# Down projection of a shared expert's last 48 hidden units with full 128-row tiles instead of 64-row tiles, and two PSUM banks given other owners

## The chip, the cores and the metric

The kernel runs on one NeuronCore of a Trainium2 chip. The metric is the device time of one execution in microseconds (us). Before the change the median of three runs is 128.36 us (128.35 to 128.98).

Five engines work side by side, each through its own instruction stream in order: PE (TensorE, matmuls; its weight loads are shown apart as PEld), DVE (VectorE), ACT (ScalarE), POOL (GpSimd) and SP (SyncE, here only for DMA). They wait for one another by semaphores. Matmul results go to PSUM, which has 8 banks of 512 float32 columns by 128 partitions; all 8 are in use.

## The reference

The input x is 16 sequences of 256 tokens with 128 features. After a layer norm it goes through an attention-like block and through a mixture of experts, and both are added to x:

```
xn = layernorm(x)
# attention, per sequence
w   = exp(tanh((xn @ W + b) @ xn.T * decay)), zero on the diagonal   # decay[s,t] = 1/(|s-t|+1e-7)
att = (w / (rowsum(w) + 1e-7)) @ xn
# 8 routed experts, hidden size 176, the best 2 of sigmoid(xn @ gate_w.T) + bias
routed = sum over the 2 experts of relu(score * xn @ w_up.T)^2 @ w_down.T          # bf16 operands
# shared expert, hidden size 176 = 128 + 48, float32
shared = relu(xn @ shared_w_up.T)^2 @ shared_w_down.T
out = x + att + routed + shared
```

The change is about the last 48 of the shared expert's 176 hidden units ("the rest").

## The kernel before

The work goes in 8 chunks of 2 sequences, which is 4 tiles of 128 tokens (512 tokens). A chunk passes through a software pipeline three rounds deep, written out by hand: in round k the PE does the first part of chunk k (transposes of xn, gate logits and rest, projection, dots), the middle of chunk k-1 (attention times xn, shared expert up, routed experts up) and the down projections of chunk k-2. What sets the order is each engine's instruction order in the code and the semaphores; nothing is planned by a scheduler.

The steps that the prediction speaks of:

- `rest(c)` (line 618) computes gate logits (8) and the rest's hidden units (48) for both sequences of the chunk at once: the 64-column weight `restT` is used twice, once for each sequence, and the two results lie in partitions 0 to 63 and 64 to 127 of the bank `small`. So the rest's hidden values of sequence h (tiles 2h and 2h+1) sit in partitions 64h to 64h+63 of `rest_hidden`, 256 tokens along the free axis.
- `shared_down(c)` (lines 685 to 701) opens the output of a chunk. Line 697 multiplies the rest: four matmuls whose contraction runs over 64 rows, upper half and lower half of the array in turn, 128 output columns each. Line 700 multiplies the 128 main hidden units: four matmuls over all 128 rows, 128 columns each. Both in float32. A float32 matmul stands in the trace as two records, so line 697 has 8 records and line 700 has 8.
- `down_tile(c, t)` (line 708) adds the routed experts, 11 bf16 matmuls for each tile of 128 tokens. It needs `hiddenT`, which SP's DMA queue transposes from `hidden` (line 177).
- `finish(c)` on DVE (line 534) adds PSUM and `resid` into `final`, and SP stores it (line 186). The last chunk is finished and stored in two halves (`finish_last`, `store_last`, lines 526 and 181).
- `dots(c, q)` (line 641) writes the products of sequence q into one bank, `dots`, for both sequences; the DVE takes it by `weigh(c, q)` (line 489), and the second dots wait for that.
- `up_tile(c, t)` (line 681) and `gate(c, t)` (line 498): the routed experts' up projection into the three banks `h_ps`, and the DVE's pass that empties them. One waits for the other.

PSUM banks before: `h_ps` 3, `dots` 1, `small` 1, `side` 1, `out_ps` 2 (two tiles of 128 columns in each, half of each bank). In the last chunk the output lies in `small` and `dots` instead.

Of the kernel before, what the change touches and what calls it, by code (L numbers as in the profile page):

```python
# [5 lines left out]
ALU = mybir.AluOpType  # L6
# [6 lines left out]
P = 128  # L13
D = 128
S = 256
E = 8
HID = 176
TAIL = HID - P
NH = E * HID
KT = NH // P  # L20
Q = 2
TILES = 4
CH = TILES * P
# [2 lines left out]


W_AT, REST_AT, B_AT, EB_AT, EARLY = 0, D, D + 64, D + 65, D + 65 + E
SUP_AT, SDOWN_AT, STAIL_AT, LATE = 0, P, P + D, P + D + D


def moe_attention_kernel(nc, x, early, late, up, down, out):
    NCH = x.shape[0]

    with ExitStack() as ctx:
        def sb(name, shape, dt=F32):
            return ctx.enter_context(nc.sbuf_tensor(name, shape, dt))

        def ps(name, shape, dt=F32):
            return ctx.enter_context(nc.psum_tensor(name, shape, dt))  # L40

        def sem(name):
            return ctx.enter_context(nc.semaphore(name))

        early_sb = sb("early_sb", [P, EARLY])
        late_sb = sb("late_sb", [P, LATE])
# [7 lines left out]
        ebias = early_sb[:, EB_AT:EB_AT + E]  # L54
        supT = late_sb[:, SUP_AT:SUP_AT + P]
        sdown_main = late_sb[:, SDOWN_AT:SDOWN_AT + D]
        sdown_tail = late_sb[:, STAIL_AT:STAIL_AT + D]

        ident = sb("ident", [P, P])
        dist_i = sb("dist_i", [P, 3 * P], I32)  # L60
# [19 lines left out]
        resid = sb("resid", [P, 2, TILES, D])  # L80
        final = sb("final", [P, NCH, TILES, D])
# [15 lines left out]
        rest_hidden = sb("rest_hidden", [P, 4, S])  # L97

        h_ps = ps("h_ps", [P, 3 * CH])
        dots_ps = ps("dots", [P, CH])  # L100
        small = ps("small", [P, CH])
        side = ps("side", [P, CH])
        out_ps = ps("out_ps", [P, 2 * CH])

        x_loaded = [sem(f"x_loaded{c}") for c in range(NCH)]
        early_loaded, late_loaded = sem("early_loaded"), sem("late_loaded")
# [14 lines left out]
        proj_made, proj_taken = sem("proj_made"), sem("proj_taken")  # L121
        dots_made, dots_taken = sem("dots_made"), sem("dots_taken")
# [7 lines left out]
        out_made, final_ready, stored = sem("out_made"), sem("final_ready"), sem("stored")  # L130
# [5 lines left out]
        def wait(engine, s, value):  # L136
            if value > 0:
                engine.wait_ge(s, value)
# [7 lines left out]
        LAST = NCH - 1  # L146

        def shared_bank(c):
            if c == 0:
                return out_ps[:, 0:CH]  # L150
            return (small if c == LAST else side)[:, :]

        def dots_bank(c, q):
            return out_ps[:, CH:2 * CH] if c == 0 and q == 1 else dots_ps[:, :]

        def out_bank(c, h):
            if c < LAST:
                return out_ps[:, h * CH:h * CH + 2 * P]
            return (dots_ps if h else small)[:, 0:2 * P]

        def out_at(c, t):
            return out_bank(c, t // 2)[:, (t % 2) * P:(t % 2 + 1) * P]

        def hT_count(c):
            return 16 * (c // 2 + 1)
# [3 lines left out]
        @block.sync  # L169
        def _(sp):  # L170
            def load_x(c):
                sp.dma_start(x_sb[:, c, :, :].rearrange("p t d -> p (t d)"), x[c, :, :]).then_inc(x_loaded[c], 16)

            def turn(c, t):
                sp.wait_ge(squared, TILES * c + t + 1)
                wait(sp, out_made, TILES * (c - 2) + t + 1)
                sp.dma_start_transpose(hiddenT[:, c % 2, t, :, :], hidden[:, t, :]).then_inc(hT_loaded[c % 2][t], 16)

            def store_last(h):
                sp.wait_ge(final_ready, LAST + h + 1)  # L180
                sp.dma_start(out[LAST, :, 2 * h * D:(2 * h + 2) * D],
                             final[:, LAST, 2 * h:2 * h + 2, :].rearrange("p t d -> p (t d)")).then_inc(stored, 16)

            def store(c):
                sp.wait_ge(final_ready, c + 1)
                sp.dma_start(out[c, :, :], final[:, c, :, :].rearrange("p t d -> p (t d)")).then_inc(stored, 16)

            sp.dma_start(x_sb[:, 0, 0:2, :].rearrange("p t d -> p (t d)"), x[0, :, 0:2 * D]).then_inc(x_loaded[0], 16)
            load_x(1)
            sp.dma_start(late_sb[:, :], late).then_inc(late_loaded, 16)  # L190
            for c in range(2, NCH):
                load_x(c)
            for k in range(1, NCH):
                turn(k - 1, 0)
                turn(k - 1, 1)
                turn(k - 1, 2)
                if k >= 2:
                    store(k - 2)
                turn(k - 1, 3)
            for t in range(TILES):  # L200
                turn(LAST, t)
            store(LAST - 1)
            store_last(0)
            store_last(1)
            sp.wait_ge(stored, 16 * (NCH + 1))

# [98 lines left out]
        def _(act):  # L305
# [43 lines left out]
            def relu_shared(c):  # L349
                act.wait_ge(sup_made, c + 1)  # L350
                wait(act, sup_squared, c - 1)
                a.activation(srelu[:, c % 2, :], shared_bank(c), ACT.Relu).then_inc(sup_taken, 1)  # L352
# [50 lines left out]
        def _(dve):  # L403
            v = nc.vector
# [114 lines left out]
                        op0=ALU.mult, op1=ALU.add)  # L519
                last.then_inc(attn_taken, 1)  # L520

            def finish_last(h):
                dve.wait_ge(out_made, TILES * LAST + 2 * h + 2)
                dve.wait_ge(attn_taken, NCH)
                dve.wait_ge(first_resid, NCH)
                v.tensor_tensor(final[:, LAST, 2 * h:2 * h + 2, :],
                                out_bank(LAST, h).rearrange("p (t d) -> p t d", t=2),
                                resid[:, LAST % 2, 2 * h:2 * h + 2, :], ALU.add).then_inc(final_ready, 1)

            def finish(c):  # L530
                dve.wait_ge(out_made, TILES * (c + 1))
                dve.wait_ge(attn_taken, c + 1)
                dve.wait_ge(first_resid, c + 1)
                v.tensor_tensor(final[:, c, :, :].rearrange("p (h t) d -> p h (t d)", h=2),
                                out_ps[:, :].rearrange("p (h n) -> p h n", h=2)[:, :, 0:2 * P],
                                resid[:, c % 2, :, :].rearrange("p (h t) d -> p h (t d)", h=2), ALU.add
                                ).then_inc(final_ready, 1)

            set_constants()
            decay_distance()  # L540
# [6 lines left out]
            for k in range(0, NCH):  # L547
                f, c, o, g = k, k - 1, k - 2, k + 1
# [42 lines left out]
            attend(LAST)  # L591
            gate(LAST, 3)
            finish(LAST - 1)
            finish_last(0)
            finish_last(1)

        @block.tensor
        def _(pe):
            t_ = nc.tensor
# [34 lines left out]

            def dots(c, q):
                pe.wait_ge(proj_taken, c + 1)
                if c > 0 or q == 0:
                    wait(pe, dots_taken, Q * c + q)
                for k in range(2):
                    at = q * S + k * P  # L640
                    last = t_.matmul(dots_bank(c, q)[:, k * S:(k + 1) * S], xnT[:, c % 4, at:at + P],  # L641
                                     projT[:, c % 2, q * S:(q + 1) * S], start=True, stop=True)
                last.then_inc(dots_made, 1)
# [41 lines left out]
            def shared_down(c):  # L685
                pe.wait_ge(rest_squared, c + 1)
                pe.wait_ge(sup_squared, c + 1)
                if c < LAST:
                    wait(pe, final_ready, c)
                    wait(pe, dots_taken, Q if c == 0 else 0)  # L690
                else:
                    pe.wait_ge(dots_taken, Q * (c + 1))
                    pe.wait_ge(proj_taken, c + 1)
                for i in range(2):
                    for h in range(2):
                        rows = slice(64 * h, 64 * h + 64)
                        t_.matmul(out_at(c, 2 * h + i), rest_hidden[rows, c % 4, i * P:(i + 1) * P],  # L697
                                  sdown_tail[rows, :], start=(i == 0), stop=False, skip_group_check=True)
                for t in range(TILES):
                    t_.matmul(out_at(c, t), shidden[:, c % 2, t * P:(t + 1) * P], sdown_main,  # L700
                              start=False, stop=False, skip_group_check=True)

            def down_tile(c, t):
                if c == 0 and t == 0:
                    pe.wait_ge(down_cast, 1)
                pe.wait_ge(hT_loaded[c % 2][t], hT_count(c))
                for j in range(KT):
                    last = t_.matmul(out_at(c, t), hiddenT[:, c % 2, t, j, :], downT[:, j, :],  # L708
                                     start=False, stop=(j == KT - 1), skip_group_check=True)
                last.then_inc(out_made, 1)  # L710
# [17 lines left out]
            for k in range(1, NCH):  # L728
                f, c, o = k, k - 1, k - 2
# [28 lines left out]
            c, o = LAST, LAST - 1  # L758
# [9 lines left out]
            for t in range(1, TILES):  # L768
                down_tile(o, t)
            shared_down(c)  # L770
            for t in range(TILES):
                down_tile(c, t)


# [42 lines left out]
```

## Time and profile before

| | |
|---|---|
| median of 3 runs | 128.36 us |
| the profiled execution, its own time | 128.68 us |
| its span, first to last instruction | 126.9 us |
| PE busy (matmuls) | 115.0 us, 91% |
| DVE busy | 105.8 us, 83% |
| ACT busy | 87.4 us, 69% |
| POOL busy | 64.8 us, 51% |
| granted TensorE clock | 0.999 of 2.4 GHz |
| share of PE in the chain that ended last | 71% |
| of it line 697 / line 700 | 3.6% / 6.0% |

A matmul record begins when it starts to stream its columns and lasts until its last result is out, so that records of a dense stream overlap: what one costs is the distance from its start to the next start, not its length. Where the text says "from start to start" it means this.

### The profile page before, as it was taken

The numbers are of one execution on the slowest core, as the hardware profiler recorded it, in microseconds if no ns is written. First come the engines' busy times: TensorE is split into PE (matmuls) and PEld (weight loads), VectorE is DVE, ScalarE is ACT, GpSimd is POOL, SyncE is SP. The second block draws the span as 40 slices with busy tenths as digits, with TensorE's granted clock in tenths as the row PEclk, the third lists the DMA queues.
The fourth block names the chain that finished last, engine by engine and source line by source line (L and its number), as shares of the span: only waits on it lengthen the run. The fifth ranks groups of instructions, "written<-read, shape, count | busy, mean of one in ns | idle before, by whom it ended". The sixth has DMA issues, their size and how long they took to land.

```text
span 126.9 us, 2706 instructions
## 1 busy us (share of the span) xinstructions
PE 115.0 (91%) x904; PEld 84.3 (66%) x904; DVE 105.8 (83%) x319; ACT 87.4 (69%) x122; POOL 64.8 (51%) x105
## 2 busy tenths in 40 slices
PE   3978686789999999999999999999999999999951
PEld 3955355348757784878668784877587857667951
DVE  5785994999898979997999799997998598959511
ACT  1217659598769776997499766976697669986400
POOL 4339719993794269516971499238943403250000
PEclk9999999999999999999999999999999999999999
DMA  4998000976194667479955977573957494869991
GB/s 88 395 403 323 3 0 0 178 139 120 35 179 80 157 119 141 86 167 83 181 114 114 130 156 142 102 177 71 128 119 176 87 142 86 187 125 191 144 229 62
DMA packets 49261, 17.64 MB, mean 139 GB/s; under 512 B 46432, under 2 KB 47200, under 8 KB 49248
## 3 DMA queue, kind: packets, MB, share of 16 engines
q1 hardware_dynamic: 48672, 15.80, 62.1%
q10 hardware_dynamic: 576, 1.68, 3.6%
q8 instruction: 7, 0.11, 0.4%
q14 instruction: 6, 0.05, 0.2%
HBM read 3.84 MB, written 2.10 MB: 47 GB/s over the span
## 4 chain that ended last, share of the span: by engine, by line
PE 71%; DVE 9%; POOL 8%; issue 4%; ACT 3%; DMA 3%; POOLq 0%; DVEq 0%
PE h_ps L681 13%; PE out_ps L708 11%; PE side L658 9%; PE dots L641 8%; PE out_ps L700 6%; DVE gated L498 5%; PE small L633 4%; PE out_ps L715 4%; PE side L670 4%; PE out_ps L697 4%; PE small L618 3%; DMA hiddenT<-hidden 3%; PE small L610 3%; POOL xn L233 2%; ACT hidden L366 1%
## 5 line engine op out<-in xcount | busy, mean ns | idle before, releaser
L498 DVE SCALAR_TENSOR_TENSOR gated<-h_ps,gates 128x1408 bf16<-128x1408 f32 x32 | 51.7, 1616 | 7.2 <-PE h_ps L681 7.1
L366 ACT ACTIVATE hidden<-gated 128x1408 bf16<-128x1408 bf16 x32 | 44.0, 1377 | 9.5 <-DVE gated L498 9.5
L681 PE MATMUL h_ps<-upT,xnTb 128*128 128x512 bf16 (+1 forms) x96 | 24.3, 362 | 1.9 <-DVE gated L498 1.9
L708 PEld LDWEIGHTS out_ps<-downT,hiddenT 128*128 128x128 bf16 x308 | 19.4, 98 | 4.4
L233 POOL TENSOR_SCALAR xn<-x_sb,meanvar,rstd 128x128 f32<-128x128 f32 x28 | 21.9, 796 | 0.6
L708 PE MATMUL out_ps<-downT,hiddenT 128*128 128x128 bf16 x308 | 21.4, 219 | 0.0
L251 POOL TENSOR_SCALAR_AFFINE_SELECT probs<-probs 128x256 f32<-128x256 f32 x16 | 6.5, 408 | 29.1 <-ACT probs L347 29.1
L641 PE MATMUL dots<-projT,xnT 128*128 128x256 f32 x60 | 16.4, 395 | 1.4 <-ACT projT L338 1.4
L658 PE MATMUL side<-xn,probs 128*128 128x129 f32 x128 | 17.0, 275 | 0.1
L658 PEld LDWEIGHTS side<-xn,probs 128*128 128x128 f32 x128 | 15.9, 191 | 1.7 <-POOL probs L251 0.5
L641 PEld LDWEIGHTS dots<-projT,xnT 128*128 128x128 f32 x60 | 10.2, 189 | 7.8 <-ACT projT L338 7.0
L681 PEld LDWEIGHTS h_ps<-upT,xnTb 128*128 128x128 bf16 x96 | 8.3, 98 | 9.7 <-DVE gated L498 3.9
L257 POOL TENSOR_TENSOR shidden<-srelu 128x512 f32<-128x512 f32 x8 | 8.3, 1039 | 5.9 <-ACT srelu L352 5.8
L489 DVE TENSOR_TENSOR weighted<-dots,decay 128x512 f32<-128x512 f32 x15 | 10.3, 686 | 0.8 <-PE dots L641 0.8
L342 ACT ACTIVATE weighted<-weighted 128x512 f32<-128x512 f32 x16 | 10.0, 625 | 1.1 <-DVE weighted L489 0.9
L347 ACT ACTIVATE probs<-weighted 128x512 f32<-128x512 f32 x16 | 10.1, 630 | 0.5
L338 ACT ACTIVATE projT<-small,early_sb 128x512 f32<-128x512 f32 x7 | 4.8, 687 | 6.3 <-PE small L633 6.3
L228 POOL TENSOR_TENSOR rstd<-var_eps,minus_half 128x4 f32<-128x4 f32 x8 | 8.3, 1041 | 0.7
L321 ACT ACTIVATE xnT<-small 128x512 f32<-128x512 f32 x8 | 4.7, 583 | 5.7 <-PE small L610 5.7
L700 PE MATMUL out_ps<-late_sb,shidden 128*128 128x128 f32 x56 | 8.1, 288 | 0.0
L358 ACT ACTIVATE scaled<-side,rownorm 128x128 f32<-128x128 f32 x16 | 5.0, 362 | 4.3 <-DVE rownorm L511 4.3
L633 PE MATMUL small<-xnT,early_sb 128*128 128x512 f32 x14 | 7.5, 616 | 0.0
(86 smaller groups left out, 164.2 us busy)
## 6 DMA issues: line engine op xcount, KB each, us to landing
x_sb<-in_x SPq DMA_DIRECT2D x7, 256.0 KB, 7.8
out_y<-final SPq DMA_DIRECT2D x7, 256.0 KB, 2.6
up_raw<-in_up ACTq DMA_DIRECT2D x1, 704.0 KB, 5.5
down_raw<-in_down ACTq DMA_DIRECT2D x1, 704.0 KB, 7.5
hiddenT<-hidden SPq DMA_TRANSPOSE x32, 3.6
out_y<-final SPq DMA_DIRECT2D x2, 128.0 KB, 1.9
late_sb<-in_late SPq DMA_DIRECT2D x1, 192.0 KB, 6.4
x_sb<-in_x ACTq DMA_DIRECT2D x1, 128.0 KB, 2.5
```

What stands on the lines that cost most here:

```text
L233: g.tensor_scalar(xn[:, c, t, 0:D], x_sb[:, c, t, :], meanvar[:, c % 2, t, 0:1], rstd[:, c % 2, t:t + 1], ALU.subtract, ALU.mult).then_inc ...
L342: a.activation(weighted[:, c % 2, q, :], weighted[:, c % 2, q, :], ACT.Tanh).then_inc(tanh_done, 1)
L347: a.activation(probs[:, c % 2, q, :], weighted[:, c % 2, q, :], ACT.Exp).then_inc(exp_done, 1)
L366: a.activation(hidden[:, t, :], gated[:, t, :], ACT.Square).then_inc(squared, 1)
L489: v.tensor_tensor(weighted[:, c % 2, q, :], dots_bank(c, q), decay[:, :], ALU.mult).then_inc(dots_taken, 1)
L498: v.scalar_tensor_tensor(out=gated[:, t, :].rearrange("p (e h) -> p e h", e=E), in0=h_ps[:, 0:NH].rearrange("p (e h) -> p e h", e=E), scal ...
L633: t_.matmul(proj_bank(c)[:, :], W_sb, xnT[:, c % 4, :], start=True, stop=True).then_inc(proj_made, 1)
L641: last = t_.matmul(dots_bank(c, q)[:, k * S:(k + 1) * S], xnT[:, c % 4, at:at + P], projT[:, c % 2, q * S:(q + 1) * S], start=True, stop=True)
L658: last = t_.matmul(side[:, t * (D + 1):(t + 1) * (D + 1)], probs[:, c % 2, q, k * S + t * P:k * S + (t + 1) * P], xn[:, c, 2 * q + k, 0:D ...
L681: last = t_.matmul(h_ps[:, at:to], xnTb[:, c % 4, t * P:(t + 1) * P], upT[:, at:to], start=True, stop=True)
L700: t_.matmul(out_at(c, t), shidden[:, c % 2, t * P:(t + 1) * P], sdown_main, start=False, stop=False, skip_group_check=True)
L708: last = t_.matmul(out_at(c, t), hiddenT[:, c % 2, t, j, :], downT[:, j, :], start=False, stop=(j == KT - 1), skip_group_check=True)
```

## The change

The two 64-row halves of the rest are no longer two groups of matmuls. `sdown_tail` (48 rows of weights, present twice, in the upper and in the lower half of the partitions, 128 columns) becomes `sdown_rest`, a block-diagonal array of 128 rows and 256 columns: the upper half of the rows holds the weights in columns 0 to 127, the lower half in columns 128 to 255, and zeros elsewhere. One matmul over all 128 rows with 256 columns then gives tile i and tile 2+i together. Two such matmuls stand where four stood. The array `late` grows from 384 to 512 columns.

The output of a chunk is now one bank (`out_ps`, four tiles side by side); `dots` has two banks, one for each sequence, and the waits follow. In the last chunk the output lies in the two `dots` banks: tiles 0 and 2 in one, 1 and 3 in the other; so the routed down projection takes the tiles in the order 0, 2, 1, 3, and the two last stores take tiles 0 and 2, then 1 and 3, each in two pieces of 128 columns (512 bytes) instead of one of 256 (1,024 bytes).

```diff
-SUP_AT, SDOWN_AT, STAIL_AT, LATE = 0, P, P + D, P + D + D
+SUP_AT, SDOWN_AT, STAIL_AT, LATE = 0, P, P + D, P + D + 2 * D
...
-        sdown_tail = late_sb[:, STAIL_AT:STAIL_AT + D]
+        sdown_rest = late_sb[:, STAIL_AT:STAIL_AT + 2 * D]
...
-        dots_ps = ps("dots", [P, CH])
+        dots_ps = ps("dots", [P, 2 * CH])
...
-        out_ps = ps("out_ps", [P, 2 * CH])
+        out_ps = ps("out_ps", [P, CH])
...
         def dots_bank(c, q):
-            return out_ps[:, CH:2 * CH] if c == 0 and q == 1 else dots_ps[:, :]
+            return dots_ps[:, q * CH:(q + 1) * CH]
...
+        def out_pair(c, i):
+            if c < LAST:
+                return out_ps[:, :].rearrange("p (h i d) -> p h i d", h=2, i=2)[:, :, i, :]
+            return dots_ps[:, i * CH:i * CH + 2 * P].rearrange("p (h d) -> p h d", h=2)
...
-            def store_last(h):
-                sp.wait_ge(final_ready, LAST + h + 1)
-                sp.dma_start(out[LAST, :, 2 * h * D:(2 * h + 2) * D],
-                             final[:, LAST, 2 * h:2 * h + 2, :].rearrange("p t d -> p (t d)")).then_inc(stored, 16)
+            def store_last(i):
+                sp.wait_ge(final_ready, LAST + i + 1)
+                sp.dma_start(out[LAST, :, :].rearrange("p (h i d) -> p h i d", h=2, i=2)[:, :, i, :],
+                             final[:, LAST, i:TILES:2, :]).then_inc(stored, 16)
...
             def dots(c, q):
                 pe.wait_ge(proj_taken, c + 1)
-                if c > 0 or q == 0:
-                    wait(pe, dots_taken, Q * c + q)
+                wait(pe, dots_taken, Q * (c - 1) + q + 1)
...
                 for i in range(2):
-                    for h in range(2):
-                        rows = slice(64 * h, 64 * h + 64)
-                        t_.matmul(out_at(c, 2 * h + i), rest_hidden[rows, c % 4, i * P:(i + 1) * P],
-                                  sdown_tail[rows, :], start=(i == 0), stop=False, skip_group_check=True)
+                    t_.matmul(out_pair(c, i), rest_hidden[:, c % 4, i * P:(i + 1) * P], sdown_rest,
+                              start=(i == 0 or c == LAST), stop=False, skip_group_check=True)
                 for t in range(TILES):
                     t_.matmul(out_at(c, t), shidden[:, c % 2, t * P:(t + 1) * P], sdown_main,
                               start=False, stop=False, skip_group_check=True)
...
             shared_down(c)
-            for t in range(TILES):
+            for t in (0, 2, 1, 3):
                 down_tile(c, t)
```

On PE, this is the stretch of round 3 around `shared_down(1)`, as the instructions stand in the program before. A row is a line, an operation, output<-inputs and the output's shape; `restT` is in `early_sb`, all shared expert's other weights in `late_sb`.

```order
L658 MATMUL side<-xn,probs 128x129 x4
L618 MATMUL small<-xnT,early_sb 64x256 x2
L697 MATMUL out_ps<-late_sb,rest_hidden 128x128 x4
L700 MATMUL out_ps<-late_sb,shidden 128x128 x4
L681 MATMUL h_ps<-upT,xnTb 128x512 x2
```

And the same stretch now:

```order
L656 MATMUL side<-xn,probs 128x129 x4
L617 MATMUL small<-xnT,early_sb 64x256 x2
L691 MATMUL out_ps<-late_sb,rest_hidden 128x2x128 x2
L694 MATMUL out_ps<-late_sb,shidden 128x128 x4
L679 MATMUL h_ps<-upT,xnTb 128x512 x2
```

Four matmuls of 128 columns have become two of 256, whose output is two pieces of one bank; what stands ahead and behind is the same.

At the end of PE's program, before (the last chunk's `shared_down` and its four `down_tile`):

```order
L708 MATMUL out_ps<-downT,hiddenT 128x128 x33
L697 MATMUL small<-late_sb,rest_hidden 128x128
L697 MATMUL dots<-late_sb,rest_hidden 128x128
L697 MATMUL small<-late_sb,rest_hidden 128x128
L697 MATMUL dots<-late_sb,rest_hidden 128x128
L700 MATMUL small<-late_sb,shidden 128x128 x2
L700 MATMUL dots<-late_sb,shidden 128x128 x2
L708 MATMUL small<-downT,hiddenT 128x128 x22
L708 MATMUL dots<-downT,hiddenT 128x128 x22
```

and now:

```order
L702 MATMUL out_ps<-downT,hiddenT 128x128 x33
L691 MATMUL dots<-late_sb,rest_hidden 128x256 x2
L694 MATMUL dots<-late_sb,shidden 128x128 x4
L702 MATMUL dots<-downT,hiddenT 128x128 x44
```

The last chunk's output has left `small` for the second bank of `dots`; the order of the four tiles in the last row (0, 2, 1, 3) does not show in it.

## Rows read from the trace of the kernel before

**Rows 1.** Busy time by engine in one round: stretch, then busy us and records.
```profile
42.07:55.52 13.45, 13.45 (x111) 9.88 (x111) 12.60 (x39) 10.52 (x16) 8.08 (x12) 1.00 0.62 129
```

**Rows 2.** Chain of work that ended last: start us, us, what.
```profile
30.25 0.65 PE out_ps L697 x8
...
97.52 0.65 PE out_ps L697 x8
...
111.90 0.65 PE out_ps L697 x8
...
119.98 3.55 DMA hiddenT<-hidden
...
123.57 0.80 PE dots L708 x11
...
124.40 0.42 DVE final L526
```

**Rows 3.** Timeline of PE, 43.0 to 45.9: start us, us, records, [idle before <-releaser].
```profile
43.05 0.65 PE L618 MATMUL small<-xnT,early_sb 128*64 128x256 f32 x4
43.64 0.71 PE L697 MATMUL out_ps<-late_sb,rest_hidden 64*128 64x128 f32 x8
44.28 1.16 PE L700 MATMUL out_ps<-late_sb,shidden 128*128 128x128 f32 x8
45.28 0.76 PE L681 MATMUL h_ps<-upT,xnTb 128*128 128x512 bf16 x3
```

**Rows 4.** Timeline of PE, from 118.5: the last chunk's lines 697 and 700.
```profile
118.65 0.37 PE L697 MATMUL small<-late_sb,rest_hidden 64*128 64x128 f32 x1
118.66 0.37 PE L697 MATMUL dots<-late_sb,rest_hidden 64*128 64x128 f32 x1
118.86 0.27 PE L697 MATMUL small<-late_sb,rest_hidden 64*128 64x128 f32 x1
...
119.09 0.27 PE L697 MATMUL dots<-late_sb,rest_hidden 64*128 64x128 f32 x1
119.30 0.71 PE L700 MATMUL small<-late_sb,shidden 128*128 128x128 f32 x4
119.84 0.61 PE L700 MATMUL dots<-late_sb,shidden 128*128 128x128 f32 x4
120.29 1.39 PE L708 MATMUL small<-downT,hiddenT 128*128 128x128 bf16 x22
```

**Rows 5.** Timeline of PE, 39.5 to 42.1: float32 matmuls of 256 columns, dense stream.
```profile
39.99 1.03 PE L641 MATMUL dots<-projT,xnT 128*128 128x256 f32 x4
40.86 0.78 PE L708 MATMUL out_ps<-downT,hiddenT 128*128 128x128 bf16 x11
```

**Rows 6.** Timeline of PE, 50.8 to 51.9: the same form after a wait.
```profile
50.83 1.13 PE L641 MATMUL dots<-projT,xnT 128*128 128x256 f32 x4
51.80 0.38 PE L681 MATMUL h_ps<-upT,xnTb 128*128 128x512 bf16 x1
```

**Rows 7.** Timeline of PE at 51.32: the second record of these four alone.
```profile
51.15 0.38 PE L641 MATMUL dots<-projT,xnT 128*128 128x256 f32 x1
```

**Rows 8.** Timeline of PE, 9.65 and 10.2: line 633's two records, right after line 618.
```profile
9.49 0.70 PE L633 MATMUL side<-xnT,early_sb 128*128 128x512 f32 x1
...
10.03 0.59 PE L633 MATMUL side<-xnT,early_sb 128*128 128x512 f32 x1
```

**Rows 9.** Timeline, 46.0 to 47.8: DVE's gate pass and the matmuls that it releases.
```profile
46.07 1.62 DVE L498 SCALAR_TENSOR_TENSOR gated<-h_ps,gates 128x1408 bf16<-128x1408 f32 x1 [0.73 <-PE h_ps L681]
...
47.76 0.39 PE L681 MATMUL h_ps<-upT,xnTb 128*128 128x512 bf16 x1
```

**Rows 10.** Timeline, 111.1 to 114.6: `shared_down` of chunk 6, in the tail.
```profile
111.14 0.77 PE L681 MATMUL h_ps<-upT,xnTb 128*128 128x512 bf16 x3 [0.28 <-DVE gated L498]
...
111.83 0.71 PE L697 MATMUL out_ps<-late_sb,rest_hidden 64*128 64x128 f32 x8
...
113.62 0.33 PEld L681 LDWEIGHTS h_ps<-upT,xnTb 128*128 128x128 bf16 x3 [0.17 <-DVE gated L498]
```

**Rows 11.** DMA issues: output<-input, engine, count, KB each, median us to landing.
```profile
out_y<-final SPq DMA_DIRECT2D x7, 256.0 KB, 2.6
...
out_y<-final SPq DMA_DIRECT2D x2, 128.0 KB, 1.9
late_sb<-in_late SPq DMA_DIRECT2D x1, 192.0 KB, 6.4
```

More of the change, by code:

```diff
@@ L149, in shared_bank, with out_at @@
             if c == 0:
-                return out_ps[:, 0:CH]
+                return out_ps[:, :]
             return (small if c == LAST else side)[:, :]
         def dots_bank(c, q):
-            return out_ps[:, CH:2 * CH] if c == 0 and q == 1 else dots_ps[:, :]
-        def out_bank(c, h):
+            return dots_ps[:, q * CH:(q + 1) * CH]
+        def out_at(c, t):
             if c < LAST:
[L158 to L162, printed above, removed]
+                return out_ps[:, t * P:(t + 1) * P]
+            return dots_ps[:, (t % 2) * CH + (t // 2) * P:(t % 2) * CH + (t // 2 + 1) * P]
+        def out_pair(c, i):
+            if c < LAST:
+                return out_ps[:, :].rearrange("p (h i d) -> p h i d", h=2, i=2)[:, :, i, :]
+            return dots_ps[:, i * CH:i * CH + 2 * P].rearrange("p (h d) -> p h d", h=2)
         def hT_count(c):
@@ L520, in attend, with finish_last @@
                 last.then_inc(attn_taken, 1)
-            def finish_last(h):
-                dve.wait_ge(out_made, TILES * LAST + 2 * h + 2)
+            def finish_last(i):
+                dve.wait_ge(out_made, TILES * LAST + 2 * i + 2)
                 dve.wait_ge(attn_taken, NCH)
                 dve.wait_ge(first_resid, NCH)
-                v.tensor_tensor(final[:, LAST, 2 * h:2 * h + 2, :],
-                                out_bank(LAST, h).rearrange("p (t d) -> p t d", t=2),
-                                resid[:, LAST % 2, 2 * h:2 * h + 2, :], ALU.add).then_inc(final_ready, 1)
+                v.tensor_tensor(final[:, LAST, i:TILES:2, :], out_pair(LAST, i),
+                                resid[:, LAST % 2, i:TILES:2, :], ALU.add).then_inc(final_ready, 1)
             def finish(c):
@@ L533, in finish @@
                 dve.wait_ge(first_resid, c + 1)
[L534 to L537, printed above, removed]
+                v.tensor_tensor(final[:, c, :, :].rearrange("p t d -> p (t d)"), out_ps[:, :],
+                                resid[:, c % 2, :, :].rearrange("p t d -> p (t d)"), ALU.add).then_inc(final_ready, 1)
             set_constants()
@@ L689, in shared_down @@
                     wait(pe, final_ready, c)
-                    wait(pe, dots_taken, Q if c == 0 else 0)
                 else:
                     pe.wait_ge(dots_taken, Q * (c + 1))
-                    pe.wait_ge(proj_taken, c + 1)
                 for i in range(2):
-                    for h in range(2):
-                        rows = slice(64 * h, 64 * h + 64)
-                        t_.matmul(out_at(c, 2 * h + i), rest_hidden[rows, c % 4, i * P:(i + 1) * P],
-                                  sdown_tail[rows, :], start=(i == 0), stop=False, skip_group_check=True)
+                    t_.matmul(out_pair(c, i), rest_hidden[:, c % 4, i * P:(i + 1) * P], sdown_rest,
+                              start=(i == 0 or c == LAST), stop=False, skip_group_check=True)
                 for t in range(TILES):
@@ L799 @@
     late[:, SDOWN_AT:SDOWN_AT + D] = sdown[0:P]
-    for at in (E, 64 + E):
-        late[at:at + TAIL, STAIL_AT:STAIL_AT + D] = sdown[P:HID]
+    for h in range(2):
+        late[64 * h + E:64 * h + E + TAIL, STAIL_AT + h * D:STAIL_AT + (h + 1) * D] = sdown[P:HID]
     up = get["L0_ffn_w_up"].reshape(NH, D).T
```

## The prediction

> **What bounds the kernel now.** I read the chain of waits first, then the busy time by rounds, then the timeline of PE around lines 697 and 700. The reader is to see in the chain a start of many engines, then from some 2 us ahead of line 697's first piece (30.25 [rows 2]) PE alone, piece behind piece, through six rounds, and then a tail of DVE, ACT and DMA. In the rounds PE is the bound: in the round from 42.07 to 55.52 it is busy 13.45 us of 13.45, DVE 12.60 [rows 1]. Line 697 stands on the chain in every round from that at 30.25 to that at 97.52, which is 6 times, and once more in the tail at 111.90 [rows 2]. So whatever PE spends more or less in `shared_down` counts six times, if nothing in the round gives way. The end is set by the last transpose (119.98, 3.55 us), the last down tile (123.57), the last add (124.40) and the last store [rows 2].
>
> **The rest's matmuls, before.** From line 697's first start to line 681's start it is 45.28 - 43.64 = 1.64 us: 0.64 for line 697 and 1.00 for line 700 [rows 3]. The last chunk writes two banks, so that the trace keeps the records apart, and shows what these numbers are made of [rows 4]. The records of the two halves go in pairs, 118.65 with 118.66: two 64-row matmuls stream at once. The first pair takes 0.21 until the next (118.86), the others (118.86 to 119.09, two steps) 0.115 each. From the last pair at 119.09 to line 700 at 119.30 it is 0.21, which is 0.10 more than a pair streams: the array empties before its form changes. Then line 700's first four records take 119.84 - 119.30 = 0.54 and its next four 120.29 - 119.84 = 0.45, or 0.113 each; so the first record after a change of form costs 0.10 extra, because the second weight load cannot run ahead under a matmul that isn't there yet. A change of form thus costs about 0.20: 0.10 to empty and 0.10 for a load that nothing covers.
>
> **The rest's matmuls, now.** Two matmuls over 128 rows with 256 columns, so four records. Before has this form in line 641: 40.86 - 39.99 = 0.87 for four records in a dense stream, 0.218 each [rows 5]. Zeros in the weights save nothing that I can see: a record is as long as its columns. After a wait the same four take 51.80 - 50.83 = 0.97, because the first takes 51.15 - 50.83 = 0.32 [rows 6, 7]. Which applies? What stands ahead is line 618, whose form is 64 columns wide, so there is still one change of form. Line 633 stands behind the same line 618 in the first chunk: its first record takes 10.03 - 9.49 = 0.54 [rows 8], while 512 columns cost 2 x 0.218 = 0.435 by rows 5; the exposed 0.10 is there too. I take 0.97. Line 700 then follows in the same form: no emptying, no exposed load, 8 x 0.113 = 0.90. Sum 1.87 against 1.64: **+0.23 us** a round. Seen as a difference: four records of 0.218 in place of four pairs of 0.11 are +0.43, and one change of form less is -0.20. The emptying ahead of the first start, behind line 618, is the same before and now. Unknown is only the output in two pieces of one bank, 256 columns apart, which no row has. Bounds from both sides: if the wide matmul finds its first load covered, 0.87 + 0.90 - 1.64 = +0.13; if each of its four records pays the exposed 0.10 of rows 7, 1.28 + 0.90 - 1.64 = +0.54; if it cost no more than the pairs do, -0.20 (a rival below). Nearest is line 641 after a wait, so +0.23.
>
> The Trainium skill says under "Key Properties" of TensorEngine Tiling (Array Packing) that a change of tiling mode drains the TensorE. The trace agrees, with the 0.10 above, and by that rule alone, without the columns, the change would bring 0.20 a round; the rows on columns outweigh it. TensorE: Matmul & The Clock Gate, in its part on packing small matmuls, says in the Trainium skill that a weight load overlaps a running matmul only if the row groups differ. By that rule each full-row record would show its load. The trace disagrees: line 700 and line 641 run at 0.113 and 0.218 from start to start in one row group [rows 4, 5].
>
> **Does the round give way?** PE waits at two places of a round. It waits for the gate pass of 46.07 before line 681 at 47.76, and that pass itself sat idle 0.73 us for PE's line 681, which comes behind `shared_down` [rows 9]: both shift together. It waits for ACT's projection copy before line 641 at 50.83 [rows 6], and that copy waits for PE's line 633. DVE has 13.45 - 12.60 = 0.85 us of room [rows 1]. So nothing absorbs it: 6 x 0.23 = **+1.38 us**.
>
> **The tail's two `shared_down`.** At 111.83 what stands ahead is line 681, of full form; before there was a change of form, now there is none. Line 697 started at 111.83 after an emptying of 0.10, so line 681's columns end at about 111.73; there the wide matmuls start with their load covered, and they end at 111.73 + 0.87 + 0.90 = 113.50. The next line 681 is held by DVE: its load starts at 113.62, after 0.17 of idle that the gate pass ended [rows 10]. The gate pass hides it: 0. If that cover went, it would cost at most 1.77 - 1.64 = 0.13. The last chunk's goes from 118.65 to 120.29 [rows 4]; now again without a change of form, so 1.77 in place of 1.64, then three down tiles, which at 1.39 us for two of them [rows 4] are over at about 118.65 + 1.77 + 2.1 = 122.5, before the last transposed tile is there at 123.52 (119.98 + 3.55) [rows 2]. Hidden: 0. Tile 2 goes ahead of tile 1 and needs its transpose one tile earlier than before; should it wait, that delays the first of the two last stores, which is not the one that ends the kernel, and PE has a microsecond in hand before tile 3.
>
> **The last store.** 128 KB in 256 pieces of 512 bytes instead of 128 of 1,024. The stores of 256 KB, 128 pieces of 2,048 bytes, land after 2.6 us and those of 128 KB after 1.9 [rows 11]. By bytes alone the new one takes 1.9 (+0). If instead every piece cost as much as one of 1,024 bytes, it would be like twice the bytes: 2.6, +0.7. I take **+0.1**, nearest to the row with the same bytes; it ends the kernel, so it counts in full. Below zero there is nothing: no row has smaller pieces and more speed.
>
> **Edits that I cost at nothing.** `dots` in two banks drops a wait on `weigh`; the wait was already over when PE got there, since PE's only stalls before line 641 are ACT's. `finish` reads one bank instead of two, same elements. `late` grows by a third, from 192 KB, which land 6.4 us after their issue at the program's start [rows 11]; a third more is 2.1 us. Its first reader, line 670, stands in PE's order well behind line 633's records at 9.49 and 10.03 [rows 8], so the cover is the first chunk's norm, transposes, logits and dots; were it gone, at most these 2.1 us once. The x chunks queued behind it on SP are loaded rounds ahead of their use.
>
> **Sum.** +1.38 + 0.1 = +1.5 (rounded) on the profiled execution's 128.68 us gives 130.15. That execution is 0.32 above the median of 128.36, which the timed runs will compare with: 128.36 + 1.45 = **129.8 us**.
>
> **Rivals.**
> 1. *Faster: the change of form was the cost.* If the wide matmuls took no longer than the pairs (0.11 a record), the round would lose 0.20, in all -1.2 + 0.1 = 127.3 us. For it: the 0.20 is really there in rows 4. Against: four rows of 256 float32 columns, all at 0.218. What decides is whether a record of 256 columns streams in under 0.16 (4 x 0.16 + 0.10 + 0.90 = 1.64); 4%.
> 2. *No difference: the round absorbs it.* The stalls at 47.76 and 50.83 shrink by as much as PE comes later, so that at most the price of one form is left: 128.4 to 128.7. For it: PE is not the only engine near its limit. Against: both waits are released by PE's own earlier work. 8%.
> 3. *Only the columns, all loads covered.* 6 x 0.13 + 0.1 = +0.9, 129.2 us. It is the low end of my own case; 12%.
> 4. *Slower still: the two-piece output or the small store pieces.* With +0.7 for the store, 130.4; with each wide record exposing its load, 6 x 0.54 + 0.1 = +3.3, 131.7. For it: neither form is in the trace. Against: in rows 4 and 5 loads are covered. 10% together, of which the larger 2%. (It is also the way in which that rule of the Trainium skill's TensorE: Matmul & The Clock Gate on row groups would show.)
>
> **How the numbers follow.** Forecast 66%, rival 1 4%, rival 2 8%, rival 3 12%, rival 4 10%. A change below 0.5%, about 0.64 us, can't be told from none in this kernel. Faster: 4% (rival 1). Within 0.5%, up to 129.0: 8% from rival 2 and 2% of rival 3. Slower: the rest, 86%. The range runs from 129.0 (rival 3's lower part) to 130.4 (rival 4 with the dear store), which leaves out rivals 1 and 2 and a few per cent above.
>
> **What would show it.** In the profile after: four records of the rest with 0.97 from their first start to line 700's successor, and 0.90 for that (1.87 together, in six rounds); a round of 13.68 instead of 13.45; PE still busy in all of it; the gate pass of the tail still holding line 681; 1.9 to 2.0 us for the last store. If the wide records stand at under 0.2 from start to start, or the round stays at 13.45 although they take longer, the forecast is wrong, in the first case by its durations, in the second by what it says of slack.

## Result, and the profile after

The changed kernel is slower, as forecast, by a little more than forecast:

| | before | after |
|---|---|---|
| median of 6 runs each | 128.63 us (128.35 to 128.98) | 130.32 us (130.13 to 130.73) |
| ratio, 95% interval | | 1.0135 (1.0116 to 1.0155) |
| the profiled execution, its own time | 128.68 us | 130.16 us |
| its span | 126.9 us | 128.4 us |
| PE busy | 115.0 us | 116.0 us |

The forecast was 129.8 us with a range of 129.0 to 130.4; the time moved by 1.69 us where 1.45 were expected, and stands 0.08 us below the upper end of the range.

The chain of work that ended last, after (start us, us, what), answers to [rows 2]:

```profile
30.08 1.06 PE out_ps L691 x4
...
98.44 1.06 PE out_ps L691 x4
...
113.04 0.86 PE out_ps L691 x4
...
118.62 4.79 DMA hiddenT<-hidden
...
123.46 2.03 PE dots L702 x33
...
125.52 0.42 DVE final L528
```

The first of the rest's pieces stands at 30.08, 0.17 us earlier than before; the sixth at 98.44, 0.92 later. That is 68.36 us for five rounds where it was 67.27: +0.218 a round. The last add stands at 125.52 instead of 124.40, +1.12. From there to the end of the span it is 2.9 us instead of 2.5. So the span's +1.5 is six rounds of +0.22, less 0.17 that this execution had gained before the rounds began, plus 0.4 behind the last add. The 0.17 is there already at the first records of line 617 (8.73 where line 618 had 8.91), ahead of all that the change touches on PE. This start differs from execution to execution: in e11 and e10 below, whose first chunks do the same work, the rest's first piece stands at 29.83 and 30.43. No run here looks for its cause.

The timeline of PE after, in the same place as [rows 3]:

```profile
43.10 0.65 PE L617 MATMUL small<-xnT,early_sb 128*64 128x256 f32 x4
43.69 1.13 PE L691 MATMUL out_ps<-late_sb,rest_hidden 128*128 128x256 f32 x4
44.66 1.05 PE L694 MATMUL out_ps<-late_sb,shidden 128*128 128x128 f32 x8
45.55 0.76 PE L679 MATMUL h_ps<-upT,xnTb 128*128 128x512 bf16 x3
```

The wide matmuls take 44.66 - 43.69 = 0.97 from start to start where the 64-row ones took 0.64, the main part 45.55 - 44.66 = 0.89 where it took 1.00. Together 1.86 instead of 1.64. The distance from line 617 to the wide matmuls, 0.59, is what it was. One round by engine, which answers to [rows 1] (us, then busy us and records of PE, PEld, DVE, ACT, POOL):

```profile
42.16:55.83 13.67, 13.67 (x108) 10.12 (x107) 12.51 (x39) 10.52 (x16) 8.12 (x12) 1.00 0.61 127
```

PE is busy in all of the longer round as it was in the shorter one. It is the same bound with more work, and DVE has more room than before.

The tail after, which answers to [rows 10]:

```profile
112.88 1.03 PE L691 MATMUL out_ps<-late_sb,rest_hidden 128*128 128x256 f32 x4
...
113.74 1.05 PE L694 MATMUL out_ps<-late_sb,shidden 128*128 128x128 f32 x8
...
114.75 0.33 PEld L679 LDWEIGHTS h_ps<-upT,xnTb 128*128 128x128 bf16 x3 [0.15 <-DVE gated L500]
```

Behind matmuls of the same form the wide ones take 0.86 here, not 0.97, and line 679's load still waits 0.15 us for the gate pass: this `shared_down` costs nothing.

### The profile page after: what moved, and what is told of

Same layout as the page of the kernel before. It is cut to its first block, busy times and chain, and to the rows that moved or that the text cites. A ratio compares the mean times of both kernels' runs of the same rounds, so it can differ in the third digit from the quotient of the medians.

```text
span 128.4 us, 2641 instructions
## 1 busy us (share of the span) xinstructions
PE 116.0 (90%) x872; PEld 85.9 (67%) x872; DVE 105.8 (82%) x319; ACT 87.4 (68%) x122; POOL 64.9 (51%) x105
## 3 DMA queue, kind: packets, MB, share of 16 engines
q10 hardware_dynamic: 576, 1.68, 3.4%
## 4 chain that ended last, share of the span: by engine, by line
PE 72%; POOL 7%; DVE 7%; issue 4%; DMA 4%; ACT 3%; POOLq 0%; DVEq 0%
PE h_ps L679 13%; PE out_ps L702 11%; PE side L656 9%; PE dots L639 8%; PE out_ps L691 6%; PE out_ps L694 5%; PE small L632 4%; PE side L668 4%; PE out_ps L709 4%; DVE gated L500 4%; DMA hiddenT<-hidden 4%; PE small L617 3%; PE small L609 3%; POOL xn L235 2%; PE dots L702 2%
## 5 line engine op out<-in xcount | busy, mean ns | idle before, releaser
L639 PE MATMUL dots<-projT,xnT 128*128 128x256 f32 x64 | 17.2, 393 | 1.4 <-ACT projT L340 1.4
L639 PEld LDWEIGHTS dots<-projT,xnT 128*128 128x128 f32 x64 | 10.9, 189 | 7.8 <-ACT projT L340 7.0
L491 DVE TENSOR_TENSOR weighted<-dots,decay 128x512 f32<-128x512 f32 x16 | 11.0, 687 | 0.8 <-PE dots L639 0.4
L691 PE MATMUL out_ps<-late_sb,rest_hidden 128*128 128x256 f32 x28 | 7.8, 401 | 0.0
L694 PEld LDWEIGHTS out_ps<-late_sb,shidden 128*128 128x128 f32 x56 | 7.4, 192 | 0.4
```

Of the source, the lines that this page charges most:

```text
L491: v.tensor_tensor(weighted[:, c % 2, q, :], dots_bank(c, q), decay[:, :], ALU.mult).then_inc(dots_taken, 1)
L691: t_.matmul(out_pair(c, i), rest_hidden[:, c % 4, i * P:(i + 1) * P], sdown_rest, start=(i == 0 or c == LAST), stop=False, skip_group_chec ...
```

## The experiments

The time alone does not tell the parts of the change apart, since it changes a form of matmul, banks, waits, an order of tiles and a store at once. So each part was taken alone, or taken back alone. "Form" means, as in the prediction, how many rows and columns of the array a matmul uses: 128x64, 64x128 or 128x128. Each diff shows the lines that matter; what is left out between them is marked, or told in words. Each run's time is compared with executions of before that ran beside it, which is why before's median differs a little from place to place.

### e1: the wide matmuls alone

The array `sdown_rest`, the places of the tiles in before's two output banks and the way in which `finish` reads them follow the edit shown.

```diff
                 for i in range(2):
+                    if c < LAST:
+                        t_.matmul(out_ps[:, i * CH:i * CH + 2 * P], rest_hidden[:, c % 4, i * P:(i + 1) * P],
+                                  sdown_rest, start=True, stop=False, skip_group_check=True)
+                        continue
                     for h in range(2):
```

> The kernel before with one part of the change alone: the wide matmuls (128 rows, 256 columns, contiguous output in each of before's two output banks) in chunks 0 to 6; dots, waits, the last chunk and the last stores stay as before. Theory (columns cost more than the change of form saves): six rounds longer by 0.21 each, so +1.3 us (+1.0%), the stretch from the rest's first record to the next up_tile 1.86 instead of 1.64. Rival (the move of banks and the last chunk cost most of it): +0.3 us or less.

Measured: 129.91 us, 1.0113 times before (1.0093 to 1.0132), +1.35 us. PE's timeline:

```profile
43.62 1.13 PE L699 MATMUL out_ps<-late_sb,rest_hidden 128*128 128x256 f32 x4
44.59 1.05 PE L707 MATMUL out_ps<-late_sb,shidden 128*128 128x128 f32 x8
45.48 0.76 PE L684 MATMUL h_ps<-upT,xnTb 128*128 128x512 bf16 x3
```

0.97 and 0.89 again, 1.86 in all, without any of the other parts. The wide form by itself is 1.35 of the 1.69 us.

### e5: half the columns

```diff
-                    t_.matmul(out_pair(c, i), rest_hidden[:, c % 4, i * P:(i + 1) * P], sdown_rest,
+                    t_.matmul(out_pair(c, i)[:, 0, :], rest_hidden[:, c % 4, i * P:(i + 1) * P], sdown_rest[:, 0:D],
```

> The changed kernel with the rest's two matmuls cut to 128 columns, still over 128 rows: tiles 2 and 3 of each chunk lack the rest's share. Theory (a float32 record costs its columns): each of the four records takes 0.11 instead of 0.22, the first with the same exposed load 0.21; from the rest's first record to the main part's 0.54 instead of 0.97, rounds of 13.24 instead of 13.67, -2.6 us. Rival (the cost sits in the weight loads or in the two-piece output): -0.5 us or less.

Measured: 127.70 us (before 128.53 beside it), 2.6 us less than the changed kernel. PE's timeline:

```profile
43.33 0.71 PE L691 MATMUL out_ps<-late_sb,rest_hidden 128*128 128x128 f32 x4
43.88 1.06 PE L694 MATMUL out_ps<-late_sb,shidden 128*128 128x128 f32 x8
```

0.55 instead of 0.97. It is the columns that cost: half of them away, 0.42 away. In before a pair of records with 128 columns over 64 rows each took 0.115 from start to start [rows 4]; one record over 128 rows with 256 columns takes 0.22, although half of what is multiplied is zeros. The kernel of e5 leaves out the rest's share of two tiles in every chunk.

### e6: output in one piece

The tiles lie in the output bank as 0, 2, 1, 3, so that a wide matmul writes 256 columns side by side; `finish` reads them in that order.

```diff
-                return out_ps[:, :].rearrange("p (h i d) -> p h i d", h=2, i=2)[:, :, i, :]
+                return out_ps[:, 2 * i * P:(2 * i + 2) * P].rearrange("p (h d) -> p h d", h=2)
```

> The changed kernel with the tiles laid in the output bank as 0, 2, 1, 3, so that a wide matmul writes 256 columns in one piece and finish reads in another order. Theory (pieces cost PE nothing): 0.97 and 0.89 as in the changed kernel, time within 0.2 us of it. Rival (two pieces cost): each wide record shorter than 0.22, -0.3 us or more.

Measured: 130.36 us, ratio to before 1.014, where the changed kernel has 1.0135. The wide matmuls start at 43.72 and the main ones at 44.69, 0.97. The two-piece output, the one form for which before had no row, costs PE nothing.

### e12: the 64-column matmuls ahead of bf16 ones

```diff
                 if c >= 1:
+                    rest(f)
                     up_tile(c, 0)
                 attend(c, 0)
-                rest(f)
+                if c < 1:
+                    rest(f)
```

> The changed kernel with rest(f), the 64-column matmuls, ahead of up_tile(c, 0) instead of between the attention and the wide matmuls: as many changes of form, but the one out of the 64-column form leads into bf16 matmuls. Theory (an exposed load costs 0.10 with float32 weights and 0.01 with bf16 ones): the rest's wide matmuls take 0.87 instead of 0.97, -0.10 a round, -0.6 us against the changed kernel. Rival (the rest waits there for ACT's copy of the transposes, or its later takers come late): no gain, or slower.

Measured: 129.53 us beside a before of 128.43, ratio 1.0083 (1.0053 to 1.0113): +1.10 instead of +1.69. PE's timeline:

```profile
41.38 0.65 PE L617 MATMUL small<-xnT,early_sb 128*64 128x256 f32 x4
41.96 0.77 PE L679 MATMUL h_ps<-upT,xnTb 128*128 128x512 bf16 x3
42.57 1.05 PE L656 MATMUL side<-xn,probs 128*128 128x129 f32 x8
43.46 1.03 PE L691 MATMUL out_ps<-late_sb,rest_hidden 128*128 128x256 f32 x4
44.33 1.05 PE L694 MATMUL out_ps<-late_sb,shidden 128*128 128x128 f32 x8
```

As many changes of form as in the changed kernel, but the exposed load is one of bf16 weights: the up tile takes 42.57 - 41.96 = 0.61, where it takes 0.59 in a dense stream, and the wide matmuls 0.87 instead of 0.97. The round from 41.38 to the next line 617 at 54.96 is 13.58. The weight loads' own records agree: 98 ns with bf16 and about 190 with float32, before and after. The Trainium skill says in TensorE: Matmul & The Clock Gate, under weight-path perf modes, that a faster way of loading 128 weights is on for all types but float32. The 98 and 190 ns agree with it; no run here turns that way of loading on or off.

### e3, e8, e4: where in the round the rest and the main part stand

In e3 (on before) and e8 (on the changed kernel) `up_tile(c, 1)` stands between the rest's matmuls and the main ones; in e4 (on the changed kernel) it stands ahead of both.

```diff
                 if back:
-                    shared_down(o)
+                    shared_down_rest(o)
                 if c >= 1:
                     up_tile(c, 1)
                 if back:
+                    shared_down_main(o)
                     down_tile(o, 0)
```

Shown is the edit of e3 and e8; `shared_down` is cut in two for it, and the wait on `sup_squared` goes with the main part.

> The kernel before, order alone: in each round PE does the rest's 64-row matmuls, then up_tile(c, 1) in bf16, and only then the four main shared matmuls. Theory (behind a change of form the exposed load costs 0.10 with float32 weights and next to nothing with bf16 weights; and PE reaches the gate pass's next release earlier, which ends the 0.15 us stall at 47.76): 0.09 to 0.24 us less a round, -0.5 to -1.4 us. Rival (the emptying grows or the load is exposed for any weights, and the stall moves elsewhere): within 0.2 us of before.

Measured: 127.07 us, ratio 0.9892 (0.9874 to 0.9909): **1.49 us faster than before**, faster than both kernels. PE in e3 (line 700 is the rest, line 706 the main part, line 714 the down tile):

```profile
43.22 0.72 PE L700 MATMUL out_ps<-late_sb,rest_hidden 64*128 64x128 f32 x8
43.87 0.77 PE L681 MATMUL h_ps<-upT,xnTb 128*128 128x512 bf16 x3
44.47 1.05 PE L706 MATMUL out_ps<-late_sb,shidden 128*128 128x128 f32 x8
45.36 0.78 PE L714 MATMUL out_ps<-downT,hiddenT 128*128 128x128 bf16 x11
...
46.20 1.06 PE L658 MATMUL side<-xn,probs 128*128 128x129 f32 x8
...
47.69 0.78 PE L714 MATMUL out_ps<-downT,hiddenT 128*128 128x128 bf16 x11
```

and in before, the later of these places:

```profile
46.71 1.06 PE L658 MATMUL side<-xn,probs 128*128 128x129 f32 x8
47.76 0.77 PE L681 MATMUL h_ps<-upT,xnTb 128*128 128x512 bf16 x3
48.36 0.72 PE L708 MATMUL out_ps<-downT,hiddenT 128*128 128x128 bf16 x10
```

From the rest to the down tile it is 45.36 - 43.22 = 2.14, and in before 1.64 + 0.59 = 2.23: the change of form now leads into bf16 matmuls, 0.09 less. From line 658 to the next down tile it is 47.69 - 46.20 = 1.49 where it was 48.36 - 46.71 = 1.65: the stall before `up_tile(c, 2)` is gone, because the gate pass that releases it stands earlier in the round:

```profile
44.85 1.59 DVE L498 SCALAR_TENSOR_TENSOR gated<-h_ps,gates 128x1408 bf16<-128x1408 f32 x1
```

That is 2.21 behind line 618 (42.64), where it was 46.07 - 43.05 = 3.02 [rows 3, 9]. Together 0.25 a round, six times 1.5.

> The changed kernel in the order of e3: wide matmuls, up_tile(c, 1), then the main part. Theory (the 0.15 stall before up_tile(c, 2) goes, but there is no change of form between the parts that could be had cheaper): rounds 13.51 instead of 13.67, -0.9 to -1.1 us against the changed kernel, so 129.3; and against e3, in the same order, the wide form is dearer by 0.32 a round. Rival (in this order PE is released by DVE, so both forms come out alike): within 0.5 us of e3, near 127.5.

Measured: 129.29 us, 1.03 less than the changed kernel; the round is 13.51. Against e3 it is 2.2 us more in the same order, 0.31 a round and the rest in the tail. This is the dearest reading of the wide form: from the rest to `up_tile(c, 1)` it takes 44.49 - 43.53 = 0.96 where e3 takes 0.65, for of the change of form that it saves only the emptying, about 0.10, is left to set against 0.43 of columns.

> The changed kernel with shared_down (wide matmuls and main matmuls) placed behind up_tile(c, 1) instead of ahead of it. Theory: the wide matmuls' first load is covered by the bf16 matmuls ahead of it (-0.10 a round) and the stall before up_tile(c, 2) goes (-0.15), so up to -0.25 a round, -0.6 to -1.5 us against the changed kernel, near 129 us. Rival (rounds are bound by something else than PE once it saves): no more than -0.2 us against the changed kernel.

Measured: 130.74 us, ratio 1.0171 (1.0151 to 1.0192), **0.4 us slower than the changed kernel** where 0.6 to 1.5 less was expected. What my expectation had left out, in e4:

```profile
43.12 0.65 PE L617 MATMUL small<-xnT,early_sb 128*64 128x256 f32 x4
44.02 0.77 PE L679 MATMUL h_ps<-upT,xnTb 128*128 128x512 bf16 x3 [0.25 <-DVE gated L500]
```

With `shared_down` behind it, `up_tile(c, 1)` comes too early: DVE's gate pass of tile 0 is still running (42.34, 1.61 us). From line 617 to line 679 it is 0.90, where 0.59 would do. 0.10 (load) and 0.15 (the later stall) are gained as expected, 0.31 is lost: a round of 13.73. In e3 and e8 the rest's matmuls fill just this gap.

### e7: before's wait on the changed banks

```diff
-                wait(pe, dots_taken, Q * (c - 1) + q + 1)
+                wait(pe, dots_taken, Q * c + q)
```

> The changed kernel with before's wait put back: the second dots of a chunk wait until DVE has taken the first, although they have a bank of their own. Theory (the wait was over when PE got there): within 0.2 us of the changed kernel, rounds of 13.67. Rival (two banks do give something back, hidden under the wide matmuls' loss): +0.3 us or more against the changed kernel.

Measured: 132.83 us (132.03 to 133.56), ratio 1.0351. That looks like a verdict for the two banks and is none. The timeline at the start of e7:

```profile
11.43 1.13 PE L639 MATMUL dots<-projT,xnT 128*128 128x256 f32 x4 [0.62 <-ACT projT L340]
...
13.97 1.10 PE L639 MATMUL dots<-projT,xnT 128*128 128x256 f32 x4 [1.41 <-DVE weighted L491]
```

The edit put the wait on the first chunk as well, where before had none: its second dots went into a free output bank. PE stands 1.41 us there, before the rounds. In the rounds nothing changed: from line 656 at 43.80 to the next round's at 57.46 it is 13.66. So in the rounds the two banks are worth nothing, as said. The rest's first piece stands at 31.76 instead of the changed kernel's 30.08, and 0.15 of these 1.68 us were there before the dots (line 617 at 8.88 for 8.73); so the special place of before's first chunk was worth about 1.5 us, and the changed kernel keeps that by its own bank. The median stands 2.5 us above the changed kernel's, the profiled execution 1.9. The other 0.6 comes with a scatter: the mean granted clock was 0.987 of 2.4 GHz in the two longest of the four executions (133.32 and 133.56 us) and 1.0 in the two others (132.03 and 132.33). What lowered it stays open.

### e2, e10, e11: the last stores

e2 is before with 512-byte pieces read from a padded copy. e10 and e11 are the changed kernel with other last stores: e10 contiguous on both sides, e11 with strided tiles read and a contiguous output.

```diff
-                sp.dma_start(out[LAST, :, :].rearrange("p (h i d) -> p h i d", h=2, i=2)[:, :, i, :],
+                sp.dma_start(out[LAST, :, 2 * i * D:(2 * i + 2) * D].rearrange("p (h d) -> p h d", h=2),
                              final[:, LAST, i:TILES:2, :]).then_inc(stored, 16)
```

In e11 as in e10 the two middle tiles of the last chunk stand in each other's place in the output.

> The kernel before with another part alone: the two last stores read a padded copy, so that each goes in 256 pieces of 512 bytes instead of 128 of 1,024; same bytes, same moment. Theory: the last store takes 2.09 from its issue to its landing instead of 1.70, so +0.4 us. Rival (after's last store was slow because the store ahead of it is only 1.2 us older there, and not because of its pieces): +0.1 us or less, last store 1.7 to 1.8.

> The changed kernel with its last two stores contiguous on both sides (128 pieces of 1,024 bytes; the two middle tiles of the last chunk then stand in the output in each other's place). Theory (the form of the last store cost 0.39): issue 0.33 and 1.70 us from issue to landing instead of 0.53 and 2.09, so -0.3 to -0.4 us against the changed kernel. Rival (the store ahead of it, issued 1.2 us before, slows it): -0.1 us or less.

> As e10, but only the output side is contiguous: 256 pieces of 512 bytes read from strided tiles, as in e2. Theory (e2 paid 0.13 for pieces of 512 bytes, the rest of the 0.39 comes with the split on the output's side): issue 0.38, landing after 1.83, -0.2 to -0.3 us against the changed kernel. Rival (the pieces' size alone decides): issue 0.53 and landing after 2.09, no change.

Measured, with the last store's issue and landing by the trace:

| kernel | pieces | issue | to landing | last add to end of span | median, before beside it | ratio |
|---|---|---|---|---|---|---|
| before | 128 of 1,024 B | 0.333 us | 1.7 us | 2.5 us | 128.63 | |
| e10 | 128 of 1,024 B | 0.332 | 1.7 | 2.5 | 129.96, 128.43 | 1.0118 (1.0092 to 1.0144) |
| e2 | 256 of 512 B, split where it is read | 0.378 | 1.8 | 2.6 | 128.84, 128.56 | 1.0021 (1.0005 to 1.0037) |
| e11 | 256 of 512 B, split where it is read | 0.378 | 1.8 | 2.6 | 130.04, 128.43 | 1.0126 (1.0101 to 1.0151) |
| after | 256 of 512 B, split where it is read and where it is written | 0.533 | 2.1 | 2.9 | 130.32, 128.63 | 1.0135 (1.0116 to 1.0155) |

SP's row of the last store in after, and then that in e11:

```profile
125.97 0.53 SPq L183 DMA_DIRECT2D out_y<-final  x1
```

```profile
126.01 0.38 SPq L183 DMA_DIRECT2D out_y<-final  x1
```

By the trace both theories of e2 were partly right: small pieces alone cost 0.1 of the 0.4, the rest comes when the output's side is split as well. e10's store is as fast as before's although the store ahead of it is only 1.2 us older, so that the rival about the store ahead is out. The times are too coarse to confirm this. Beside their own executions of before, e10 and e11 are 1.53 and 1.61 us slower where the changed kernel is 1.69 slower, and the intervals overlap; e2's +0.28 has an interval of about 0.06 to 0.48 us, which holds 0.1 and 0.4 alike. So the 0.4 is what the profiled executions show (e9 too, with the changed kernel's store, has 0.53, 2.1 and 2.9 us), and not what the medians show.

### e9: the order of the last tiles

```diff
-                dve.wait_ge(out_made, TILES * LAST + 2 * i + 2)
+                dve.wait_ge(out_made, TILES * LAST + 3 + i)
...
-            for t in (0, 2, 1, 3):
+            for t in range(TILES):
```

> The changed kernel with the last chunk's down tiles back in the order 0, 1, 2, 3; the first of the two last halves (tiles 0 and 2) is then finished after three tiles. In the changed kernel PE waits until 123.46 for tile 2's transpose, with tile 1's work still to do, and does tiles 2, 1, 3 in one stretch. Theory (tile 3's transpose lands at 124.64 there, when PE has just done tile 1): the last add comes no earlier, within 0.15 us of the changed kernel. Rival (the order costs up to a tile): -0.4 to -0.6 us.

Measured: 130.13 us beside a before of 128.43, ratio 1.0135, exactly the changed kernel's. PE at the end of e9:

```profile
121.39 1.39 PE L702 MATMUL dots<-downT,hiddenT 128*128 128x128 bf16 x22
123.52 0.79 PE L702 MATMUL dots<-downT,hiddenT 128*128 128x128 bf16 x11 [0.74 <-DMA hiddenT<-hidden]
124.58 0.79 PE L702 MATMUL dots<-downT,hiddenT 128*128 128x128 bf16 x11 [0.27 <-DMA hiddenT<-hidden]
```

and of the changed kernel:

```profile
121.50 0.78 PE L702 MATMUL dots<-downT,hiddenT 128*128 128x128 bf16 x11
123.46 2.02 PE L702 MATMUL dots<-downT,hiddenT 128*128 128x128 bf16 x33 [1.18 <-DMA hiddenT<-hidden]
```

In the old order PE waits for tile 2 and again for tile 3. In the new one it does tiles 2, 1 and 3 in one stretch from 123.46, and reaches tile 3 at about 123.46 + 1.23 = 124.69, when its transpose has just landed. That transpose was issued at 121.11 and took 3.5. The order costs nothing, but hardly a tenth of a microsecond of room was left in this execution.

## Why the prediction was right, and where it missed

- **What bounds it.** Right: PE is busy in all of the round before and after, and six rounds carry the difference (+0.22 each; 0.23 said).
- **The wide matmuls.** Right in both parts: 0.97 for the four records with the first load exposed behind line 617, as line 641 after a wait had it [rows 6, 7], and 0.89 for the main part without it (0.90 said). e5 shows that the columns make the cost and e12 that the exposed load is what makes 0.97 of 0.87.
- **The saved change of form.** Right at 0.20: the main part lost 0.11 and the wide form enters at the same distance as before. e3 puts a price on the two halves of it: leading into bf16 matmuls, a change of form costs 0.10 instead of 0.20.
- **Two-piece output.** Its bound was open in both directions; e6 says 0.
- **No slack in the round.** Right in the kernel as changed. Both of PE's stalls moved with it. But the stall at 47.76 [rows 9] was taken for a fixed thing, and e3 shows that it hangs on where `up_tile(c, 1)` stands.
- **The tail's `shared_down`.** Right: hidden, 0.15 us of the gate pass left. The last chunk's took 121.50 - 119.69 = 1.81 where 1.77 was said, and was hidden too.
- **The order 0, 2, 1, 3.** Said to cost nothing, with "a microsecond in hand before tile 3". The cost is nothing, the microsecond was not there: tile 2's transpose landed 4.79 us after its issue, not the 3.55 read from tile 3's row [rows 2]. Before's own trace has transposes from 3.5 to 5.3 us, median 3.6, so one row was too thin a ground. It is not the order that made it slow: in e9, in the old order, PE waits for tile 2 until 123.52.
- **The last store: the term that was mis-sized.** Taken at +0.1, as nearest to the row with the same bytes; it measured +0.4 in the trace. In time, taking it back (e10) gave 0.16 us beside before, which is within the noise. The bound of 0.7 held it. Two things were seen as one: the size of the pieces (0.1) and a split on the output's side too (0.3), for which before had no row.
- **The start.** The 129.8 was set on a median of 128.36 from three runs; with six it is 128.63. Of the 0.5 us between 129.8 and 130.32, 0.27 is that. The other 0.24 is about what the trace gives: the store 0.3 dearer than taken, the six rounds 0.07 cheaper.
- **Rivals.** "The change of form was the cost" needed a wide record in under 0.16; it takes 0.22. "The round absorbs it" is out by the round of 13.67. Of "slower still", the dear store came half true by the trace (0.4 of 0.7).

## What to carry to other kernels

A change of tile form on TensorE was cheap here: 0.2 us ahead of float32 matmuls, 0.1 when bf16 weights come next. Half-height matmuls that run at once are worth more than that as soon as they save 0.2 us of columns; here they saved 0.43. So ask first what stands behind the change of form, and move a bf16 group there; here this and an earlier gate pass gave 1.5 us (e3), where padding with zeros took 1.35 (e1). Where a matmul has to be moved in a round that another engine paces, look at what its new place releases and at what it now waits for: one place further (e4) the same move lost it all.

## What the runs showed of the hardware that I had not expected

- The last store, 128 KB: 0.333 us of issue and 1.7 to land in 128 pieces; in 256 pieces 0.378 and 1.8 when it is split only where it is read, 0.533 and 2.1 when it is split where it is written as well. A store split only where it is written was not run.
- Transposes by DMA of one and the same size landed after 3.55 us (the last of before) or 4.79 (the next to last of after). A tail that waits for two of them must reckon with the longer.
- One wait on a semaphore that costs nothing in the rounds (13.66 us with it) held PE for 1.41 us in the first chunk (e7), where no other work stood ready to cover it.
